# A selective-scan batch with merged scans, row statistics joined on GpSimd, C's rows held in SBUF and B's fetched twice

## The chip, the cores and the metric

The kernel runs on one core of a Trainium2 chip. The metric is the device time of one execution in microseconds (us). The engines are named as the profile names them: PE (TensorE matmul, with its weight loads PEld), DVE (VectorE), ACT (ScalarE), POOL (GpSimd) and SP (SyncE, whose queue issues most DMAs).

## The reference, cut to what matters

Sixteen batches of 512 rows of 128 features go through a Mamba-like layer and a feed-forward layer, each between layer norms with a residual.

```python
def step(h, inp):                       # per batch, 512 steps, 256 channels x 16 states
    dt_t, u_t, B_t, C_t = inp
    A_bar = jnp.exp(dt_t[..., None] * A)
    h = A_bar * h + dt_t[..., None] * B_t[:, None, :] * u_t[..., None]
    y = jnp.sum(h * C_t[:, None, :], axis=-1)
    return (h, y)
...
x_dbl = x_conv @ W_x
dt_low, B_mat, C_mat = jnp.split(x_dbl, [DT_RANK, DT_RANK + D_STATE], axis=-1)
delta = jax.nn.softplus(dt_low @ W_dt + b_dt)
y = _selective_scan(x_conv, delta, A, B_mat, C_mat, D)
y = y * _silu(z)
return residual + y @ W_out
...
h = jax.nn.silu(_tlin(x, w1_w, w1_s)) * _tlin(x, w2_w, w2_s)
h = jax.nn.gelu(_tlin(h, h1_w, h1_s), approximate=False)
h = jax.nn.gelu(_tlin(h, h2_w, h2_s), approximate=False)
return _tlin(h, w3_w, w3_s)
...
x = x + _layernorm(_L0_attn_ref(_layernorm(x, axis=-1), ...), axis=-1)
x = x + _layernorm(_L0_ffn_ref(_layernorm(x, axis=-1), ...), axis=-1)
```

## The kernel before, in words

**Tiling.** A batch's 256 channels are two halves (c = 0, 1) of 128 partitions, and its 512 time steps lie along the columns. For each of 16 states n and each half c there is one recurrence over 512 columns; such a pair is a chunk, 32 per batch.

**One chunk.** ACT writes the decay exp(a*delta) into a PSUM bank of `ring` (`decays`, L331; three banks). POOL multiplies du = delta*u by the row of B for this state, broadcast over the partitions (`inputs`, L632), for both halves at once: 128x1024 into one slot of `state` (eight slots). DVE runs the recurrence in place over the bank (`scans`, L799, one instruction for 512 columns), and multiplies by C's row into `state` (`products`, L812). PE adds these products into the two y banks by transposing matmuls (`units`, `add_y`, L1020). After the 16 states DVE gates y with silu(z) (`gate`, L824).

**B and C.** The 32 rows of B and C of a batch are stored to HBM (`store_rows`, L281) and fetched back broadcast to all partitions, two rows (512 KB) at a time: `b_wide` and `c_wide` have two such slots each. The loads stand in SP's one queue, each behind a wait for the use that frees its slot.

**Norms.** For each of four norms per batch (pre, o1, x2, fin) DVE takes the statistics of four row tiles (`bn_stats`, L783) and joins each tile's two partial statistics (`bn_aggr`, L788); POOL makes 1/sqrt of them in a few operations on 128x4 (`root` L644 to L652, `pre_root` L663 to L677).

**Softplus.** delta is made on ACT from Abs, Relu, Exp, Ln and Silu, and joined on DVE by `take_series` (L867) and `deltas` (L877); `delta_u` (L885) makes du once per batch. `skips` (L427) scales x_conv by D on ACT for PE to add.

**Feed-forward.** Two first layers, two 512x512 layers with Gelu and a last one run on PE one to two batches behind; where a layer's input is split in two parts, ACT writes the upper one by a second Gelu (`first_gelus_upper`, L520) and POOL the difference (`lower_first_gelus`, L740).

**Order.** Each engine runs a hand-written list, `step(s)`, once per batch; the lists are unrolled for the first and last batches and run as a loop of two batches between. Nothing reorders them: an engine that waits holds all that stands behind. A step has work of five batches (s+2 to s-3).

Of the kernel before, what the change touches and what calls it, by code (L numbers as in the profile page):

```python
# [5 lines left out]
F32 = mybir.dt.float32  # L6
# [11 lines left out]
P = 128  # L18
# [8 lines left out]
H_SLOTS = 8  # L27
B_GROUP = 2
B_SLOTS = 2
B_GROUPS = NS // B_GROUP  # L30
CHUNKS = NS * DC
RING = 3
ROOT_STEPS = {"pre": 8, "o1": 4, "x2": 3, "fin": 4}
# [43 lines left out]
def ring_wait(b, q):  # L77

    if q >= RING:
        return b * CHUNKS + q - RING + 1  # L80
    return (b - 1) * CHUNKS + max(r for r in range(CHUNKS) if r % RING == q) + 1


def mamba_ffn(nc, x, ident_d, norm_w, norm_b, w_ssm_d, w_z_d, conv_w_d, conv_b, w_x_d, w_dt_d, b_dt,
# [6 lines left out]
    with ctx:  # L91
# [21 lines left out]
        s1, s2, hs1, hs2 = (sb(n, [P, HC]) for n in ("s1", "s2", "hs1", "hs2"))  # L113
# [10 lines left out]
        skip_p = sb("skip_p", [P, DC, SEQ])  # L124
# [4 lines left out]
        state = sb("state", [P, H_SLOTS, DC, SEQ])  # L129
        b_wide = sb("b_wide", [P, B_SLOTS, B_GROUP, SEQ])  # L130
        c_wide = sb("c_wide", [P, B_SLOTS, B_GROUP, SEQ])
# [14 lines left out]
        x_conv = sb("x_conv", [P, DC, SEQ])  # L146
        yg_t = sb("yg_t", [P, DC, SEQ])
        sp_abs = sb("sp_abs", [P, DC, SEQ])
# [8 lines left out]
        nmean, vn, r2, nmean_x2 = (sb(n, [P, TT]) for n in ("nmean", "vn", "r2", "nmean_x2"))  # L157
# [3 lines left out]
        y_ps = [ctx.enter_context(nc.psum_tensor(f"y{c}", [P, TT, P], F32)) for c in range(DC)]  # L161
        ring = [ctx.enter_context(nc.psum_tensor(f"ring{k}", [P, SEQ], F32)) for k in range(RING)]
        work = [ctx.enter_context(nc.psum_tensor(f"work{k}", [P, SEQ], F32)) for k in range(3)]
        NORMED, DBL, PROJECT, ROWS, LAST, RESULT = 1, 2, 0, 2, 2, 1
        CONV, GATE, DELTA, GATED = (1, 2), (0, 0), (0, 1), (0, 2)
        FIRST, FIRST2 = (2, 0, 2, 0), (2, 0, 1, 2)
        SECOND, THIRD = (0, 2, 0, 1), (0, 2, 1, 2)
# [6 lines left out]
        c_loaded = [sem(f"c_loaded{s}") for s in range(B_SLOTS)]  # L174
# [7 lines left out]
        skip_ready, skip_added = sem("skip_ready"), sem("skip_added")  # L182
# [4 lines left out]
        delta_ready, du_ready = sem("delta_ready"), sem("du_ready")  # L187
# [34 lines left out]
        def _(sp):  # L222
            def b_groups(s, ahead, groups):

                if not s.has(ahead):
                    return
                b = s.i + ahead
                for g in groups:
                    if g == 0:
                        sp.wait_ge(rows_stored, (b + 1) * 16)  # L230
                        stand(sp, sp_passed)
                    wait(sp, input_ready, b * NS + (g - B_SLOTS + 1) * B_GROUP)
                    stand(sp, sp_passed)
                    rows = bc_rows[s.slot(ahead), 0, g * B_GROUP:(g + 1) * B_GROUP, :]
                    sp.dma_start(b_wide[:, g % B_SLOTS, :, :], rows.partition_broadcast(P)).then_inc(b_loaded[g % B_SLOTS], 16)

            def c_groups(s, ahead, groups):
# [4 lines left out]
                for g in groups:  # L242
# [48 lines left out]
            def step(s):  # L291
                c_groups(s, 0, [1])
                b_groups(s, 0, [2, 3])
                store_out(s, -3)
                c_groups(s, 0, [2])
                b_groups(s, 0, [4])
                c_groups(s, 0, [3])
                load_residual(s, 0)
                b_groups(s, 0, [5])
                store_rows(s, 1)  # L300
                c_groups(s, 0, [4, 5])
                b_groups(s, 0, [6, 7])
                load_x(s, 2)
                c_groups(s, 0, [6])
                b_groups(s, 1, [0])
# [11 lines left out]
        def _(act):  # L317
# [101 lines left out]
            def skips(s, ahead, chunks):  # L419

                if not s.has(ahead):
                    return
# [869 lines left out]
```

## Time and profile before

| | us |
|---|---|
| median of 3 runs | 1318.68 (1312.5 to 1319.32) |
| the profiled execution | 1314.98 |
| its span, first to last instruction | 1313.2 |
| mean granted TensorE clock | 0.942 of full |

| engine | busy us | share of the span |
|---|---|---|
| DVE | 1127.8 | 86% |
| ACT | 1125.8 | 86% |
| PE | 1060.7 | 81% |
| POOL | 944.7 | 72% |

A busy share is an average over the span. The head (the first scan comes at 65.92) and the tail behind the last scan have other limits than the sixteen steps between. A row of the timeline gives start, duration, engine, line, operation, result and operands, and in brackets the idle time before it and what ended that. Two instructions of one engine can overlap in such rows by some 0.05 to 0.1 us, so the time between two starts is what an instruction costs its queue.

### The profile page before, as it was taken

How to read it: one execution, taken by the hardware profiler on the slowest of the kernel's cores; microseconds unless marked ns; L12 is line 12 of the kernel's file. 1: busy time of each engine (PE TensorE's matmuls, PEld its weight loads, DVE VectorE, ACT ScalarE, POOL GpSimd, SP SyncE). 2: the span in 40 equal slices, each digit the busy share in tenths (PEclk: the TensorE clock that was granted, in tenths of full speed). 3: DMA queues.
4: the chain of work that ended last, by engine and by line, in shares of the span. 5: the costliest groups of instructions: out<-in, count | busy, mean ns of one | idle time of the engine just before them, and what ended most of it. 6: DMA issues, size and time to landing. Idle time of an engine off the chain costs nothing. (4 is left out here: it accounts for less than half of the span.)

```text
span 1313.2 us, 18840 instructions
## 1 busy us (share of the span) xinstructions
PE 1060.7 (81%) x4673; PEld 674.9 (51%) x4673; DVE 1127.8 (86%) x1722; ACT 1125.8 (86%) x1497; POOL 944.7 (72%) x855
## 2 busy tenths in 40 slices
PE   0374789898888989898888989888888989886875
PEld 0143456465545546465655546564555646564633
DVE  0389999999999999999999999999999999999620
ACT  2676798999898999999899898989899899987765
POOL 4275868878777778878777878877777878867322
PEclk9776899999999999999999999999999999997988
DMA  3233433334343443334333433433333333433100
GB/s 132 74 126 133 139 137 121 122 121 145 100 130 116 135 137 129 123 121 143 104 126 108 145 123 122 129 130 110 120 123 127 128 128 118 137 132 105 43 0 18
DMA packets 66323, 152.95 MB, mean 116 GB/s; under 512 B 6896, under 2 KB 32176, under 8 KB 65968
## 3 DMA queue, kind: packets, MB, share of 16 engines
q1 hardware_dynamic: 64496, 148.89, 33.7%
q10 hardware_dynamic: 1728, 3.04, 0.6%
q14 instruction: 73, 0.60, 0.1%
q8 instruction: 26, 0.43, 0.1%
HBM read 146.67 MB, written 5.24 MB: 116 GB/s over the span
## 5 line engine op out<-in xcount | busy, mean ns | idle before, releaser
L799 DVE TENSOR_TENSOR_SCAN ring<-ring,state 128x512 f32<-128x512 f32 x512 | 622.4, 1222 | 38.3 <-ACT ring L331 37.4
L632 POOL TENSOR_TENSOR state<-du,b_wide 128x1024 f32<-128x1024 f32 x256 | 600.9, 2368 | 30.4 <-DVE du L885 10.5
L331 ACT ACTIVATE ring<-delta,a_neg 128x512 f32<-128x512 f32 x512 | 345.2, 685 | 71.1 <-DVE state L812 64.4
L812 DVE TENSOR_TENSOR state<-ring,c_wide 128x512 f32<-128x512 f32 x512 | 343.3, 679 | 3.6 <-issue 0.7
L1020 PE MATMUL y<-ident,state 128*128 128x128 f32 x2048 | 268.3, 283 | 18.3 <-DVE state L812 18.3
L1020 PEld LDWEIGHTS y<-ident,state 128*128 128x128 f32 x2048 | 243.3, 146 | 73.3 <-DVE state L812 38.6
L1035 PE MATMUL work<-hid_a,h 128*128 128x512 f32 x512 | 236.6, 612 | 37.9 <-ACT delta L449 36.4
L320 ACT ACT_TABLE_LOAD x149 | 191.2, 1283 | 19.4 <-DMA skip<-in_skip 16.8
L740 POOL TENSOR_TENSOR hid_b_lo<-whole,hid_b_hi 128x512 fp32r<-128x512 f32 x64 | 94.5, 1486 | 121.4 <-ACT hid_b_hi L520 104.3
L1035 PEld LDWEIGHTS work<-hid_a,h 128*128 128x128 f32 x512 | 96.8, 196 | 155.7 <-issue 153.6
L1110 PE MATMUL work<-xn_t,w_conv 128*128 128x512 f32 x256 | 116.7, 599 | 0.0
L1058 PE MATMUL work<-hid_b_hi,h_hi 128*128 128x512 f32 x256 | 79.4, 434 | 24.4 <-issue 24.4
L1058 PE MATMUL work<-xf_hi,w_hi 128*128 128x512 f32 x128 | 61.6, 481 | 31.2 <-DVE xf_lo L859 10.4
L1110 PEld LDWEIGHTS work<-xn_t,w_conv 128*128 128x128 f32 x256 | 49.6, 194 | 54.4 <-issue 53.1
L1058 PE MATMUL work<-hid_b_lo,h_hi 128*128 128x512 f32 x256 | 77.4, 428 | 0.0
L1058 PEld LDWEIGHTS work<-hid_b_hi,h_hi 128*128 128x128 f32 x256 | 45.4, 197 | 34.8 <-issue 28.4
L1035 PE MATMUL work<-hid_a,w 128*128 128x512 f32 x128 | 58.7, 601 | 4.4 <-ACT hid_a L531 4.4
L531 ACT ACTIVATE hid_a<-work,hs 128x512 f32<-128x512 f32 x64 | 41.8, 686 | 22.9 <-PE work L1058 22.6
L1058 PEld LDWEIGHTS work<-hid_b_lo,h_hi 128*128 128x128 f32 x256 | 53.1, 208 | 13.4
L509 ACT ACTIVATE whole<-work,hs 128x512 f32<-128x512 f32 x64 | 43.9, 686 | 15.2 <-POOL hid_b_lo L740 9.1
L644 POOL TENSOR_SCALAR ve_fin<-mv_fin 128x4 f32<-128x4 f32 x16 | 3.2, 198 | 73.6 <-DVE mv_fin L788 73.6
L1058 PEld LDWEIGHTS work<-xf_hi,w_hi 128*128 128x128 f32 x128 | 25.4, 199 | 57.2 <-issue 37.3
(101 smaller groups left out, 1478.1 us busy)
## 6 DMA issues: line engine op xcount, KB each, us to landing
b_wide<-bc_rows SPq DMA_DIRECT2D x128, 512.0 KB, 3.9
c_wide<-bc_rows SPq DMA_DIRECT2D x128, 512.0 KB, 3.7
x_in<-in_x SPq DMA_DIRECT2D x16, 256.0 KB, 4.2
x_res<-in_x SPq DMA_DIRECT2D x16, 256.0 KB, 3.0
out<-out_t SPq DMA_DIRECT2D x16, 256.0 KB, 3.5
state<-in_h ACTq DMA_DIRECT2D x1, 1024.0 KB, 5.6
h<-in_h ACTq DMA_DIRECT2D x1, 1024.0 KB, 10.4
bc_rows<-dbl SPq DMA_DIRECT2D x16, 64.0 KB, 1.6
```

What stands on the lines that cost most here:

```text
L320: nc.scalar.preload_act_table_set("natural_log_exp_and_others")
L331: nc.scalar.activation(ring[q % RING][:, :], delta[:, s.slot(ahead), c, :], ACT.Exp, scale=a_neg[:, c, n:n + 1]).then_inc(decay_ready, 1)
L509: nc.scalar.activation(whole[:, o % 2, :], work[SECOND[o]][:, :], ACT.Gelu, scale=hs1[:, o:o + 1]).then_inc(g1_ready, 1)
L531: nc.scalar.activation(hid_a[:, o, :], work[THIRD[o]][:, :], ACT.Gelu, scale=hs2[:, o:o + 1]).then_inc(g2_ready, 1)
L632: nc.gpsimd.tensor_tensor(state[:, n % H_SLOTS, :, :], du[:, s.slot(ahead), :, :], b_wide[:, g % B_SLOTS, k:k + 1, :].to_broadcast([P, DC, ...
L740: nc.gpsimd.tensor_tensor(hid_b_lo[:, o, :], whole[:, o % 2, :], hid_b_hi[:, o, :].bitcast(F32), ALU.subtract).then_inc(lo_ready, 1)
L799: nc.vector.tensor_tensor_scan(ring[q % RING][:, :], ring[q % RING][:, :], state[:, n % H_SLOTS, c, :], 0.0, ALU.mult, ALU.add).then_inc(s ...
L812: nc.vector.tensor_tensor(state[:, n % H_SLOTS, c, :], ring[q % RING][:, :], c_wide[:, g % B_SLOTS, k, :], ALU.mult).then_inc(prod_ready, 1)
L1020: done = mm(y_ps[c][:, t, :], rows[:, c, t * P:(t + 1) * P], ident[:, :], is_transpose=True, start=first and t == 0, stop=last, skip_group ...
L1035: done = mm(bank[:, :], w[:, k, o * P:(o + 1) * P], rows[:, k, :], start=k == 0, stop=k == HC - 1)
L1058: done = mm(bank[:, :], w[name][:, k, o * P:(o + 1) * P], rows[:, k, :], start=part == 0 and k == 0, stop=part == len(parts) - 1 and k == ...
L1110: done = mm(work[CONV[c]][:, :], w_conv[:, k, c * P:(c + 1) * P], xn_t[:, k:k + SEQ], start=k == 0, stop=k == TAPS - 1)
```

## The change

- **Merged scans.** A unit is now one half c and two neighbouring states, and its two recurrences stand one behind the other in 1024 columns: one scan (`scans`) and one product for both. So that the second does not go on from the first, `cut_decays` sets the first column of delta to 1e18, whose decay is zero; the rates are kept away from zero. `ring` is two slots of two banks. The order is all of c = 0, then all of c = 1, so one y bank serves both halves and c = 0 is gated halfway.
- **B and C.** Each half needs all rows of B and C. C's eight pairs are kept in SBUF for the batch (`c_wide` has eight slots); B's are fetched for each half, 16 loads per batch into two slots. `state` has six slots of 1024 columns.
- **Norms.** `bn_aggr` goes from DVE; `moments` on POOL joins the even and odd statistics of `bn_stats` for all four tiles at once, in eight operations on 128x4 where one (`ve`) stood.
- **ACT.** The skip scaling goes; PE multiplies x_conv by a diagonal matrix of D instead (`add_skip`). The upper half of the first Gelu is a copy of its result. The softplus works in place in `du` and `sp_u`.
- All five lists are written anew.

```diff
-H_SLOTS = 8
+H_SLOTS = 6
...
-RING = 3
+RING = 2
...
-        c_wide = sb("c_wide", [P, B_SLOTS, B_GROUP, SEQ])
+        c_wide = sb("c_wide", [P, PAIRS, B_GROUP, SEQ])
...
+                for k in units:
...
+                    wait(sp, input_ready, b * UNITS + k - B_SLOTS + 1)
...
+                    sp.dma_start(b_wide[:, k % B_SLOTS, :, :], rows.partition_broadcast(P)).then_inc(b_loaded[k % B_SLOTS], 16)
...
-            def skips(s, ahead, chunks):
...
-                    nc.scalar.activation(hid_b_hi[:, o, :], work[SECOND[o]][:, :], ACT.Gelu,
-                                         scale=hs1[:, o:o + 1]).then_inc(g1hi_ready, 1)
+                    nc.scalar.activation(hid_b_hi[:, o, :], whole[:, o % 2, :], ACT.Copy).then_inc(g1hi_ready, 1)
...
+                    nc.gpsimd.tensor_tensor(state[:, k % H_SLOTS, :, :],
+                                            du[:, s.slot(ahead), c:c + 1, :].to_broadcast([P, B_GROUP, SEQ]),
+                                            b_wide[:, k % B_SLOTS, :, :], ALU.mult).then_inc(input_ready, 1)
...
+            def moments(norm, b):
+
+                done, base = rstd_done[norm], b * ROOT_STEPS[norm]
+                even, odd = bn[norm][:, :, 0:3], bn[norm][:, :, 3:6]
+                mean_2, var, between = mv[norm][:, :, 0], mv[norm][:, :, 1], ve[norm][:, :]
+                pool.wait_ge(stats_done[norm], (b + 1) * TT)
+                nc.gpsimd.tensor_tensor(between, even[:, :, 1], odd[:, :, 1], ALU.subtract).then_inc(done, 1)
+                nc.gpsimd.tensor_tensor(mean_2, even[:, :, 1], odd[:, :, 1], ALU.add).then_inc(done, 1)
+                nc.gpsimd.tensor_tensor(var, even[:, :, 2], odd[:, :, 2], ALU.add).then_inc(done, 1)
+                pool.wait_ge(done, base + 1)
+                stand(pool, pool_passed)
+                nc.gpsimd.tensor_scalar(between, between, 0.5, 1.0, ALU.mult, ALU.mult).then_inc(done, 1)
...
-                    nc.vector.bn_aggr(mv[norm][:, t, :], bn[norm][:, t, :]).then_inc(done, 1)
...
+                    row = ring[k % RING][:, :, :].rearrange("p j t -> p (j t)")
+                    nc.vector.tensor_tensor_scan(row, row, state[:, k % H_SLOTS, :, :].rearrange("p j t -> p (j t)"),
+                                                 0.0, ALU.mult, ALU.add).then_inc(scan_done, 1)
...
+                    nc.vector.tensor_tensor(state[:, k % H_SLOTS, :, :], ring[k % RING][:, :, :],
+                                            c_wide[:, k % PAIRS, :, :], ALU.mult).then_inc(prod_ready, 1)
...
+            def cut_decays(s, ahead):
...
+                    nc.vector.memset(delta[:, s.slot(ahead), :, 0:1], BIG).then_inc(delta_ready, 1)
```

**Three places in the order.** The first is POOL, at the norm x2 (`ve_x`, `rstd_x` and `mv_x` are its statistics, L632 and L627 the inputs of the recurrence). Before:

```order
L632 TENSOR_TENSOR state<-du,b_wide 128x1024 [waits y_added,b_loaded1,du_ready]
L644 TENSOR_SCALAR ve_x<-mv_x 128x4 [waits stats_x2,xf_ready]
L646 TENSOR_TENSOR rstd_x<-ve_x,mhalf 128x4 [waits rstd_x2]
L652 TENSOR_SCALAR nmean_x<-mv_x 128x4
L720 TENSOR_SCALAR o<-x,nmean_x,rstd_x 128x128 [waits rstd_x2,x2_ready]
```

The same place on POOL now:

```order
L637 TENSOR_TENSOR ve_x<-bn_x 128x4 [waits stats_x2,xf_ready]
L638 TENSOR_TENSOR mv_x<-bn_x 128x4
L639 TENSOR_TENSOR mv_x<-bn_x 128x4
L642 TENSOR_SCALAR ve_x<-ve_x 128x4 [waits rstd_x2]
L645 TENSOR_SCALAR mv_x<-mv_x 128x4 [waits rstd_x2]
L647 TENSOR_TENSOR ve_x<-ve_x 128x4 [waits rstd_x2]
L649 TENSOR_TENSOR mv_x<-mv_x,ve_x 128x4 [waits rstd_x2]
L652 TENSOR_SCALAR ve_x<-mv_x 128x4 [waits rstd_x2]
L663 TENSOR_TENSOR rstd_x<-ve_x,mhalf 128x4 [waits rstd_x2]
L669 TENSOR_SCALAR small<-mv_x 128x4
L627 TENSOR_TENSOR state<-du,b_wide 128x1024 [waits y_added,b_loaded0,du_ready]
L735 TENSOR_SCALAR o<-x,small,rstd_x 128x128 [waits rstd_x2,x2_ready]
```

Seven more operations stand between the statistics and their use, five of the eight behind a wait for POOL's own; an input has moved in ahead of the normed rows. The second place is SP, in the second half of a step (L249 and L235 are C's and B's loads, L281 the store of the next batch's rows). Before:

```order
L235 DMA b_wide<-bc_rows 128x1024 [waits input_ready]
L281 DMA bc_rows<-dbl 32x512 [waits dbl_ready,input_ready,prod_ready]
L249 DMA c_wide<-bc_rows 128x1024 [waits prod_ready] x2
L235 DMA b_wide<-bc_rows 128x1024 [waits input_ready] x2
L262 DMA x_in<-in_x 128x4x128 [waits xh_ready,xl_ready]
```

SP now, from the store of rows on (L285; L253 and L239 are C's and B's loads):

```order
L285 DMA bc_rows<-dbl 32x512 [waits dbl_ready,input_ready,prod_ready]
L239 DMA b_wide<-bc_rows 128x1024 [waits input_ready]
L253 DMA c_wide<-bc_rows 128x1024 [waits rows_stored,prod_ready]
L239 DMA b_wide<-bc_rows 128x1024 [waits input_ready]
L253 DMA c_wide<-bc_rows 128x1024 [waits prod_ready]
```

B's loads for units 11 to 15 stand singly, each but the first behind a load of the next batch's C that waits for a product of DVE; the load of x_in has moved ahead of the store. The third place is DVE, at the end of a step, where delta and du of the next batch are made. Before:

```order
L867 SCALAR_TENSOR_TENSOR du<-sp_abs,du 128x1024 [waits ln_ready,tail_ready]
L799 SCALAR_TENSOR_TENSOR ring<-ring,state 128x512 [waits input_ready,decay_ready]
L812 TENSOR_TENSOR state<-ring,c_wide 128x512 [waits c_loaded0,scan_done]
L877 TENSOR_TENSOR delta<-delta,du 128x1024 [waits relu_ready,series_done]
L799 SCALAR_TENSOR_TENSOR ring<-ring,state 128x512 [waits input_ready,decay_ready]
L812 TENSOR_TENSOR state<-ring,c_wide 128x512 [waits c_loaded1,scan_done]
L885 TENSOR_TENSOR du<-delta,x_conv 128x1024 [waits xconv_ready,delta_ready]
```

DVE now (L813 is the merged scan, L824 the product, L915 the gated products of the feed-forward layer, L879, L889 and L897 what L867, L877 and L885 were):

```order
L813 SCALAR_TENSOR_TENSOR ring<-ring,state 128x1024 [waits input_ready,decay_ready]
L915 SCALAR_TENSOR_TENSOR hid_a<-work,scales,whole 128x512 [waits l4_ready,sg_ready,u2_ready] x2
L879 SCALAR_TENSOR_TENSOR du<-sp_u,du 128x1024 [waits ln_ready,tail_ready]
L824 TENSOR_TENSOR state<-ring,c_wide 128x1024 [waits c_loaded4,scan_done]
L889 TENSOR_TENSOR delta<-delta,du 128x1024 [waits relu_ready,series_done]
L813 SCALAR_TENSOR_TENSOR ring<-ring,state 128x1024 [waits input_ready,decay_ready]
L897 TENSOR_TENSOR du<-delta,x_conv 128x1024 [waits xconv_ready,summed]
L824 TENSOR_TENSOR state<-ring,c_wide 128x1024 [waits c_loaded5,scan_done]
```

The three operations stand closer together, between units 12 and 13 of the recurrence.

## Rows read from the trace of the kernel before

**Rows 1.** The page, part 1: busy us, share of the span, instructions

```profile
PE 1060.7 (81%) x4673; PEld 674.9 (51%) x4673; DVE 1127.8 (86%) x1722; ACT 1125.8 (86%) x1497; POOL 944.7 (72%) x855
```

**Rows 2.** Busy by stretch: us, then PE, PEld, DVE, ACT, POOL, clock, DMA

```profile
602.78:677.90 75.12, 65.95 (x292) 42.70 (x292) 70.69 (x108) 68.20 (x92) 58.41 (x54) 0.95 0.38 125
```

**Rows 3.** Waits: who for whom, us in total, times, longest us

```profile
POOL hid_b_lo L740 <- ACT hid_b_hi L520: 104.3, 19, 11.5
...
DVE ring L799 <- ACT ring L331: 37.4, 64, 3.3
```

**Rows 4.** Timeline, DVE: the delta*u product of the third and the fifteenth batch

```profile
195.27 1.81 DVE L885 TENSOR_TENSOR du<-delta,x_conv 128x1024 f32<-128x1024 f32 x1
...
1088.85 1.80 DVE L885 TENSOR_TENSOR du<-delta,x_conv 128x1024 f32<-128x1024 f32 x1
```

**Rows 5.** Line L885: its durations and its first and last start

```profile
L885 DVE TENSOR_TENSOR du<-delta,x_conv x16: 1211/1806/1823, 59.1 to 1161.0; 128x1024 f32<-128x1024 f32 x16
```

**Rows 6.** Timeline, DVE, in the middle of the span

```profile
602.78 1.22 DVE L799 TENSOR_TENSOR_SCAN ring<-ring,state 128x512 f32<-128x512 f32 x1
603.91 0.67 DVE L812 TENSOR_TENSOR state<-ring,c_wide 128x512 f32<-128x512 f32 x1
604.50 1.22 DVE L799 TENSOR_TENSOR_SCAN ring<-ring,state 128x512 f32<-128x512 f32 x1
...
618.49 1.22 DVE L799 TENSOR_TENSOR_SCAN ring<-ring,state 128x512 f32<-128x512 f32 x1
619.75 0.69 DVE L812 TENSOR_TENSOR state<-ring,c_wide 128x512 f32<-128x512 f32 x1
...
633.55 1.21 DVE L867 SCALAR_TENSOR_TENSOR du<-sp_abs,du 128x1024 f32<-128x1024 f32 x1
634.68 1.22 DVE L799 TENSOR_TENSOR_SCAN ring<-ring,state 128x512 f32<-128x512 f32 x1
```

**Rows 7.** Groups by line and form: count, busy us, mean ns, idle us before

```profile
L320 ACT ACT_TABLE_LOAD x149 | 191.2, 1283 | 19.4 <-DMA skip<-in_skip 16.8
...
L427 ACT ACTIVATE skip_p<-x_conv,skip 128x512 f32<-128x512 f32 x32 | 21.2, 709 | 0.0
...
L788 DVE BATCH_NORM_AGGREGATE mv_o<-bn_o 128x2 f32<-128x6 f32 x64 | 8.1, 165 | 2.1 <-DVE mv_o L788 1.5
```

**Rows 8.** Timeline, POOL: six inputs, and three operations of pre's root

```profile
609.46 14.01 POOL L632 TENSOR_TENSOR state<-du,b_wide 128x1024 f32<-128x1024 f32 x6
...
627.46 0.20 POOL L668 TENSOR_TENSOR vn<-mv_pre,rstd_pre 128x4 f32<-128x4 f32 x1
627.74 0.20 POOL L670 TENSOR_TENSOR vn<-vn,rstd_pre 128x4 f32<-128x4 f32 x1
628.13 0.19 POOL L673 TENSOR_SCALAR vn<-vn 128x4 f32<-128x4 f32 x1 [0.20 <-POOL vn L670]
```

**Rows 9.** Line L235, B's load: time from issue to landing

```profile
DMA to landing us min/median/max: 3.3/3.9/5.8
```

**Rows 10.** The page, part 3, first queue: packets, MB, share of 16 engines

```profile
q1 hardware_dynamic: 64496, 148.89, 33.7%
```

**Rows 11.** Timeline, POOL and DVE, around the delta*u product

```profile
637.03 2.95 POOL L740 TENSOR_TENSOR hid_b_lo<-whole,hid_b_hi 128x512 fp32r<-128x512 f32 x2 [5.04 <-ACT hid_b_hi L520]
...
639.25 1.82 DVE L885 TENSOR_TENSOR du<-delta,x_conv 128x1024 f32<-128x1024 f32 x1
640.37 1.82 POOL L740 TENSOR_TENSOR hid_b_lo<-whole,hid_b_hi 128x512 fp32r<-128x512 f32 x1 [0.39 <-issue]
```

**Rows 12.** Timeline of the head: POOL's xh, ACT's xn_t, DVE's first scan

```profile
27.05 1.75 POOL L683 TENSOR_SCALAR xh<-x_in,nmean,r 128x128 f32<-128x128 f32 x4
...
30.07 0.78 ACT L382 ACTIVATE xn_t<-work,nb,nw 128x512 f32<-128x512 f32 x1 [6.14 <-PE work L1049]
...
65.92 1.23 DVE L799 TENSOR_TENSOR_SCAN ring<-ring,state 128x512 f32<-128x512 f32 x1 [0.57 <-ACT ring L331]
```

**Rows 13.** Timeline, POOL: a wait for B's load in the first batch

```profile
102.46 6.97 POOL L632 TENSOR_TENSOR state<-du,b_wide 128x1024 f32<-128x1024 f32 x3 [2.06 <-DMA b_wide<-bc_rows]
```

More of the change, by code:

```diff
@@ L222, in _, with b_groups @@
         def _(sp):
-            def b_groups(s, ahead, groups):
+            def b_groups(s, ahead, units):
                 if not s.has(ahead):
@@ L417, in copy_x_dbl @@
                 nc.scalar.activation(dbl[:, :], work[DBL][0:RANK + 2 * NS, :], ACT.Copy).then_inc(dbl_ready, 1)
-            def skips(s, ahead, chunks):
-                if not s.has(ahead):
-                    return
-                b = s.i + ahead
-                for c in chunks:
-                    act.wait_ge(xconv_ready, b * DC + c + 1)
-                    wait(act, skip_added, b)
-                    nc.scalar.activation(skip_p[:, c, :], x_conv[:, c, :], ACT.Copy,
-                                         scale=skip[:, c:c + 1]).then_inc(skip_ready, 1)
             def softplus_abs(s, ahead, chunks):
@@ L436, in softplus_abs @@
                     act.wait_ge(dtp_ready, b * DC + c + 1)
-                    wait(act, delta_ready, b)
-                    nc.scalar.activation(sp_abs[:, c, :], work[DELTA[c]][:, :], ACT.Abs,
+                    wait(act, input_ready, (b - 1) * UNITS)
+                    nc.scalar.activation(du[:, s.slot(ahead), c, :], work[DELTA[c]][:, :], ACT.Abs,
                                          bias=bdt[:, c:c + 1]).then_inc(abs_ready, 1)
@@ L779, in stats, with scans @@
             def stats(norm, b, rows):
-                done, per = stats_done[norm], 2 * TT
-                for t in range(TT):
-                    nc.vector.bn_stats(bn[norm][:, t, :], rows[:, t, :]).then_inc(done, 1)
                 wait(dve, rstd_done[norm], b * ROOT_STEPS[norm])
                 for t in range(TT):
-                    dve.wait_ge(done, b * per + t + 1)
-                    stand(dve, dve_passed)
-                    nc.vector.bn_aggr(mv[norm][:, t, :], bn[norm][:, t, :]).then_inc(done, 1)
-            def scans(s, ahead, chunks):
+                    nc.vector.bn_stats(bn[norm][:, t, :], rows[:, t, :]).then_inc(stats_done[norm], 1)
+            def scans(s, ahead, units):
                 if not s.has(ahead):
@@ L1014, in steps, with add_y @@
             def steps(split):
-                def add_y(rows, first, last):
-                    for c in range(DC):
-                        for t in range(TT):
-                            done = mm(y_ps[c][:, t, :], rows[:, c, t * P:(t + 1) * P], ident[:, :], is_transpose=True,
-                                      start=first and t == 0, stop=last, skip_group_check=True)
+                def add_y(rows, last):
+                    for t in range(TT):
+                        done = mm(y_ps[:, t, :], rows[:, t * P:(t + 1) * P], ident[:, :], is_transpose=True,
+                                  start=False, stop=last, skip_group_check=True)
                     return done
@@ L1042, in add_skip @@
                     b = s.i + ahead
-                    pe.wait_ge(skip_ready, (b + 1) * DC)
-                    wait(pe, gated, b * DC)
-                    add_y(skip_p, True, False).then_inc(skip_added, 1)
+                    pe.wait_ge(xconv_ready, b * DC + c + 1)
+                    wait(pe, gated, b * DC + c)
+                    for t in range(TT):
+                        done = mm(y_ps[:, t, :], x_conv[:, s.slot(ahead), c, t * P:(t + 1) * P], skip_diag[:, c, :], start=t == 0,
+                                  stop=False, skip_group_check=True)
+                    done.then_inc(skip_added, 1)
                 def turn(bank, rows):
```

519 lines of the change are left out of this document (253 added, 266 removed).

## The prediction

> **What bounds the kernel now.** I read the page's busy shares first [rows 1]: DVE and ACT are level at 86%, GpSimd (POOL) has 72%. A share over the whole span mixes head and tail, so the next view is one whole step (one batch through the recurrence) in the middle [rows 2]: of 75.12 us DVE is busy 70.69, ACT 68.20, POOL 58.41. The step is therefore DVE's work plus 4.4 us in which DVE waits, mostly for a decay from ACT [rows 3]: ring<-ring (the scan) waits 37.4 us for ACT over the span. The reader should see that both engines would have to give way for a gain, and that POOL has some 16 us to spare. From one delta*u product (L885, once per batch) to the next, 195.27 to 1088.85 is twelve steps [rows 4], so a full step takes 74.47 us; 59.1 us lie before the first such product, 136.2 us are the next two steps, 72.2 us the last step, and 152.2 us follow it, from the first and last starts of L885, 59.1 and 1161.0 [rows 5]. These pieces make the span of 1313.2 us.
>
> **DVE, part by part.** 32 scans and 32 products of 512 columns become 16 of 1024. A scan of 512 has the next instruction 1.13 us behind it (602.78 to 603.91), a product 0.59 us (603.91 to 604.50), and the 1024-column series operation 1.13 us (633.55 to 634.68) [rows 6]. So a product's cost beyond its columns is 2 x 0.59 - 1.13 = 0.05 us, and joining two saves that: 16 x 0.05 for the products and, taking the same for scans (a merged scan is then 2.21 us; no row shows one), 16 x 0.05. Sum 1.6 us; the ends are 0 and, at 0.13 us per join, 4. That 0.13 is what a product pays when it stands directly behind its own scan, 618.49 to 619.75 being 1.26 [rows 6]; it is paid some seven times a step in the new order and some five in the old, which I cost at 0.2. The 16 aggregations leave DVE: 16 x 0.165 = 2.6 us by their mean [rows 7], less where one starts before the other ends; I take 2.0. A memset of two columns is added, 0.1. DVE: 70.7 - 1.6 - 2.0 + 0.3 = 67.4 us.
>
> **ACT.** The 32 decays stay. Two skip scalings go (0.709 each by duration [rows 7], about 1.2 in the queue), and one of 17 table loads (1.28 [rows 7]); the four second Gelus become copies, which I cost the same. ACT: 68.2 - 2.5 = 65.7 us. The skip on TensorE becomes eight true matmuls; they stand behind waits for the gate and ahead of a unit that DVE finishes a scan later, so I cost them at nothing. If that cover is gone, eight matmuls of the kind of project_out's cost about 1 us on the path to the gate.
>
> **GpSimd, which gets the work.** Its 16 inputs keep their shape (14.01 us for six, 2.33 each [rows 8]). Each of four norms gets seven more operations on four columns. Such operations start 0.28 us apart even where each needs the one before (627.46 to 627.74), and 0.39 where a separate wait instruction stands between (627.74 to 628.13) [rows 8]. So 28 x 0.28 + 12 x 0.11 = 9.2 us a step. Now 58.4 us are busy, of which about 1 is lock (below); the gaps between its present small operations are about 1. New: 58.4 + 9.2 = 67.6 us, the longest queue of the three.
> The Trainium skill (GPSIMD Engine Reference, 4.1 Engine selection) puts elementwise work on VectorE since GpSimd takes about twice as long. By that factor the joins would cost GpSimd twice the 2.0 us that DVE gives up, and its queue would be 62.4 us and no bound; by [rows 8] they cost four to five times as much, and the sum goes by the rows.
>
> **B's second fetch.** B has still two slots, but a slot now serves one unit, not two. The load for unit k is issued when unit k-2 has been multiplied. Landing takes 3.3 to 5.8 us, median 3.9 [rows 9]; with 0.2 us for SP about 4.1. What GpSimd has to do in between covers it, except where units follow closely: unit 7 (an input and the add of x2, 2.33 + 1.25 = 3.6) waits 0.5, units 11 and 15 (one input, 2.33) wait 1.8 each, unit 10 about 0. Sum 4.1 us a step; ends 2 (landing at 3.3) and 13 (at 5.8 throughout). B loads from unit 12 on also stand behind a C load on SP that waits for a product of DVE; unit 15's is let go by product 11, some 16 us before scan 15, so that is covered. C's loads land up to half a batch early and cost nothing; all loads together go from 16 to 24 of 512 KB a step. q1's share of 33.7% [rows 10] would become about half, so there is room.
>
> **A lock between DVE and GpSimd.** The product L885 takes 1.21 us alone and 1.81 as a rule [rows 5]. The rows show why [rows 11]: it starts at 639.25 while hid_b_lo runs (two from 637.03, 2.95 us, so until 639.98) and ends 1.09 us after that; the next hid_b_lo, started at 640.37, ends 1.12 us after the DVE product. Each waits for the other whole. The other two DVE operations with both operands in SBUF, L867 and L877, meet an idle or just starting GpSimd today (L867 takes 1.21 [rows 6]). In the new order all three come where GpSimd multiplies units 13 to 15 almost without a pause. Ends: 0 (they fall into its waits for B) and 3 x 1.13 = 3.4 us for GpSimd; I take half, 1.7, since one of three falls into the wait for unit 15. DVE loses 0 to 2.3 us each time (the rest of an input); I take 2 in all.
> The Trainium skill (SBUF — State Buffer, Who interferes with whom) says that a VectorE instruction with two SBUF inputs and a GpSimd instruction that reads SBUF exclude each other, the first to issue holding the port to its end. By that rule all three may hit; that case is among the rivals.
>
> **The sum.** GpSimd 67.6 + 4.1 + 1.7 = 73.4, so a step of 73.5 us against 74.47; DVE has 67.4 + 2 and ACT 65.7, both inside it. The first batch starts earlier: today its normed rows xh are written on GpSimd only at 27.05, behind the weights' lower halves, and ACT's xn_t follows at 30.07 [rows 12]. In the new order xh stands ahead of those; ACT then ends its weights and a table load near 24 and the conv chain follows with fewer loads. 6 us are the difference of xn_t, 3 more the second load of batch 1 that no longer sits behind the store of B and C rows: first product at 50. First step 61 instead of some 66 (no joins for o1, x2 and fin yet; 14 scans, 13 products and today's 6.8 us from the product to the first scan, 59.1 to 65.92 [rows 5, 12], make 57 on DVE), second 69.5, last step 71 (no more joins of pre). After the last product DVE's step is 3 us shorter, but the joins of o1, x2 and fin lie on the closing chain with 9.2 / 4 = 2.3 us each, half of it behind ACT's queue: 153. Together 50 + 61 + 69.5 + 12 x 73.5 + 71 + 153 = 1286.5 us, with 1.8 us around the span 1288.3 for the profiled execution, against its own 1314.98. The median of the runs lies 0.28% above that execution, so 1292 us.
>
> **The rivals.**
> 1. GpSimd's new work falls wholly into its slack and DVE stays the bound. For it: its 15 us of waits, 104.3 us of them over the span for hid_b_hi [rows 3], and the new order takes these multiplications into the next step. Then a step is 67.4 + 2 + today's 4.4 of waits - about 1.8 for the decays, 72.0: 1292 - 14 x 1.5 = 1271 us. Against it: GpSimd's own sum is already above 72.
> 2. B's fetch becomes the bound, slower than before. Place: units 7, 10, 11 and 15 on GpSimd. With C's load in flight at the same time landing may go to 4.9, and the waits become 1.5 + 1.0 + 2.8 + 2.8, with unit 3 8.4 us instead of 4.1: 14 x 4.3 = 60 us, 1352. It decides from a landing of about 4.5 us. For it: GpSimd waits 2.06 us for b_wide once today [rows 13], and 5.8 is the longest landing [rows 9]. Against it: the loads of units 7, 10 and 11 have no C load ahead of them.
> 3. All three locks hit. 1.7 us more on GpSimd: 14 x 1.7 = 24 us, 1316 us, no change. For it: [rows 11]; against it the waits for B that they can fall into.
>
> **How the numbers follow.** Forecast (1278 to 1309) 0.45, rival 1 0.25, rival 3 0.14, rival 2 0.16. A difference of less than 0.5%, 6.6 us, is about what a measurement of this kernel can't tell from none: faster is below 1312. The first two cases are faster, 0.70; the third the same, 0.14; the second rival slower, 0.16. The range goes from 1258 (rival 1 with half of the 4.4 us of waits gone as well) to 1332 (landing at 4.6): some 0.08 below and 0.12 above.
>
> **What would show it.** In the profile after: POOL's busy share the highest of the three, near 68 us of a step; POOL waiting for b_wide at units 11 and 15, about 1.8 us each; DVE waiting for POOL's state rather than ACT's ring; the small operations 0.28 us apart; merged scans near 2.2 us; L867's and L877's successors longer than 1.21; the first scan near 57. Wrong would be: DVE without waits for POOL (rival 1), landings of b_wide above 4.5 (rival 2), or a ring of two slots that makes DVE wait for decays more than today.

## The result, and the profile after

The changed kernel takes 1266.8 us (median; 1262.85 to 1270.45), 0.9633 of the kernel before (95% interval 0.9603 to 0.9663): 3.7% faster. The forecast was 1292 us. Its profiled execution has a span of 1268.5 us. The page's part 1 and its first queue:

```profile
PE 1070.3 (84%) x4801; PEld 686.0 (54%) x4801; DVE 1098.3 (87%) x972; ACT 1078.6 (85%) x1452; POOL 1039.1 (82%) x1303
...
q1 hardware_dynamic: 82928, 216.01, 51.0%
```

Against [rows 1], POOL has gained 94 us of work, DVE has lost 30 and ACT 47; four engines now stand within five points of each other. The queue's share is about half, as forecast from [rows 10].

The line of the delta*u product (now L897; durations in ns, first and last start, as [rows 5]): it starts at 50.9 in the first batch and takes 1.2 us everywhere, where it took 1.8.

```profile
L897 DVE TENSOR_TENSOR du<-delta,x_conv x16: 1201/1202/1224, 50.9 to 1111.8; 128x1024 f32<-128x1024 f32 x16
```

DVE's timeline has it in the third and the fifteenth batch, as [rows 4], at:

```profile
186.14 1.20 DVE L897 TENSOR_TENSOR du<-delta,x_conv 128x1024 f32<-128x1024 f32 x1
...
1042.11 1.20 DVE L897 TENSOR_TENSOR du<-delta,x_conv 128x1024 f32<-128x1024 f32 x1
```

The twelve steps between take 71.33 us each, against 74.47 before. They are not alike: ten take 69.4 to 70.8 (median of all twelve 70.4) and two take 77.4 and 76.1. Busy time by stretch, as [rows 2], of an ordinary step and of the long one behind it:

```profile
536.72:606.79 70.07, 64.02 (x292) 40.41 (x292) 68.36 (x61) 64.28 (x88) 65.01 (x82) 0.98 0.58 196
606.79:684.19 77.40, 68.42 (x312) 43.29 (x311) 68.58 (x61) 65.94 (x91) 64.76 (x82) 0.96 0.53 171
```

In the ordinary step DVE is busy 68.4 of 70.1 us. POOL seems to have 5 us left, but the timeline of its queue shows otherwise. The joins and root of o1, then its three waits of the step, each for B:

```profile
559.08 0.20 POOL L637 TENSOR_TENSOR ve_o<-bn_o 128x4 f32<-128x4 f32 x1
559.24 0.20 POOL L638 TENSOR_TENSOR mv_o<-bn_o 128x4 f32<-128x4 f32 x1
...
559.99 0.20 POOL L647 TENSOR_TENSOR ve_o<-ve_o 128x4 f32<-128x4 f32 x1
560.27 0.20 POOL L649 TENSOR_TENSOR mv_o<-mv_o,ve_o 128x4 f32<-128x4 f32 x1
560.66 0.20 POOL L652 TENSOR_SCALAR ve_o<-mv_o 128x4 f32<-128x4 f32 x1 [0.20 <-POOL mv_o L649]
...
562.48 4.67 POOL L627 TENSOR_TENSOR state<-du,b_wide 128x1024 f32<-128x1024 f32 x2
...
568.84 2.36 POOL L627 TENSOR_TENSOR state<-du,b_wide 128x1024 f32<-128x1024 f32 x1 [0.45 <-DMA b_wide<-bc_rows]
...
584.68 2.37 POOL L627 TENSOR_TENSOR state<-du,b_wide 128x1024 f32<-128x1024 f32 x1 [1.55 <-DMA b_wide<-bc_rows]
...
603.95 2.93 POOL L627 TENSOR_TENSOR state<-du,b_wide 128x1024 f32<-128x1024 f32 x1 [0.36 <-DMA b_wide<-bc_rows]
```

Between its small operations the engine is not counted as busy, but nothing else of its list can run there: from 559.08 to 562.48 they hold the queue for 3.40 us. POOL waits for another engine or a load only three times, 2.4 us; the other 67.7 us of the step its queue is occupied. So DVE (68.4 busy, 1.5 waiting for ACT and PE) and POOL (67.7 + 2.4) end level, and the view of busy time alone would not have told it.

The lock between the two (of two such instructions, one on each engine, the second does its work only when the first has ended), as [rows 11], from the timeline of both engines:

```profile
597.93 5.65 POOL L627 TENSOR_TENSOR state<-du,b_wide 128x1024 f32<-128x1024 f32 x2
598.76 2.61 DVE L879 SCALAR_TENSOR_TENSOR du<-sp_u,du 128x1024 f32<-128x1024 f32 x1
...
602.43 2.24 DVE L889 TENSOR_TENSOR delta<-delta,du 128x1024 f32<-128x1024 f32 x1
...
606.79 1.20 DVE L897 TENSOR_TENSOR du<-delta,x_conv 128x1024 f32<-128x1024 f32 x1
606.87 2.73 POOL L698 TENSOR_SCALAR xh<-x_in,small 128x128 f32<-128x128 f32 x4
```

L879 and L889 take 1.23 and 1.22 us in the head (at 48.41 and 49.67, beside an idle POOL), 2.61 and 2.24 here; POOL's two inputs take 5.65 instead of 4.68, and its four xh operations 2.73 instead of the 1.75 of [rows 12].

The waits, as [rows 3]: in the steps DVE still waits for ACT's decays most (29.3 us over the whole span, 37.4 before), and for POOL's states it waits once, 2.3 us.

```profile
DVE ring L813 <- ACT ring L342: 29.3, 30, 4.0
```

### The profile page after: what moved, and what is told of

It is laid out like the page before. It is cut to its first block and busy times, and to the rows that moved or that the text cites. A ratio compares the mean times of both kernels' runs of the same rounds, so it can differ in the third digit from the quotient of the medians.

```text
span 1268.5 us, 18492 instructions
## 1 busy us (share of the span) xinstructions
PE 1070.3 (84%) x4801; PEld 686.0 (54%) x4801; DVE 1098.3 (87%) x972; ACT 1078.6 (85%) x1452; POOL 1039.1 (82%) x1303
## 5 line engine op out<-in xcount | busy, mean ns | idle before, releaser
L627 POOL TENSOR_TENSOR state<-du,b_wide 128x1024 f32<-128x1024 f32 x256 | 620.5, 2432 | 94.3 <-DMA b_wide<-bc_rows 45.9
L813 DVE TENSOR_TENSOR_SCAN ring<-ring,state 128x1024 f32<-128x1024 f32 x256 | 585.6, 2288 | 31.8 <-ACT ring L342 29.3
L342 ACT ACTIVATE ring<-delta,a_neg 128x512 f32<-128x512 f32 x512 | 335.9, 682 | 53.4 <-DVE state L824 51.9
L824 DVE TENSOR_TENSOR state<-ring,c_wide 128x1024 f32<-128x1024 f32 x256 | 311.8, 1218 | 4.4
L1030 PE MATMUL work<-hid_a,h 128*128 128x512 f32 x512 | 244.7, 629 | 13.3 <-ACT xn_t L393 12.1
L755 POOL TENSOR_TENSOR hid_b_lo<-whole,hid_b_hi 128x512 fp32r<-128x512 f32 x64 | 80.7, 1268 | 42.6 <-ACT hid_b_hi L525 28.0
L1056 PE MATMUL work<-hid_b_lo,h_hi 128*128 128x512 f32 x256 | 70.9, 399 | 0.0
L514 ACT ACTIVATE whole<-work,scales 128x512 f32<-128x512 f32 x64 | 43.9, 686 | 29.6 <-PE work L1030 29.2
L1056 PE MATMUL work<-xf_lo,w_hi 128*128 128x512 f32 x128 | 52.0, 407 | 0.0
L879 DVE SCALAR_TENSOR_TENSOR du<-sp_u,du 128x1024 f32<-128x1024 f32 x16 | 38.1, 2382 | 15.7 <-ACT sp_u L477 15.7
```

Of the source, the lines that this page charges most:

```text
L342: nc.scalar.activation(ring[k % RING][:, j, :], delta[:, s.slot(ahead), c, :], ACT.Exp, scale=a_neg[:, c, n:n + 1]).then_inc(decay_ready, 1)
L514: nc.scalar.activation(whole[:, o % 2, :], work[SECOND[o]][:, :], ACT.Gelu, scale=hs1[:, o:o + 1]).then_inc(g1_ready, 1)
L627: nc.gpsimd.tensor_tensor(state[:, k % H_SLOTS, :, :], du[:, s.slot(ahead), c:c + 1, :].to_broadcast([P, B_GROUP, SEQ]), b_wide[:, k % B_S ...
L755: nc.gpsimd.tensor_tensor(hid_b_lo[:, o, :], whole[:, o % 2, :], hid_b_hi[:, o, :].bitcast(F32), ALU.subtract).then_inc(lo_ready, 1)
L813: nc.vector.tensor_tensor_scan(row, row, state[:, k % H_SLOTS, :, :].rearrange("p j t -> p (j t)"), 0.0, ALU.mult, ALU.add).then_inc(scan_ ...
L824: nc.vector.tensor_tensor(state[:, k % H_SLOTS, :, :], ring[k % RING][:, :, :], c_wide[:, k % PAIRS, :, :], ALU.mult).then_inc(prod_ready, 1)
```

## The experiments

All ratios are to the kernel before, timed together with each version; the changed kernel's is 0.9633 (0.9603 to 0.9663), and 0.01 is 13 us. An ordinary step is the median of the twelve distances between the third and the fifteenth start of the delta*u product (L897 in the changed kernel).

### Which engine sets the step

**Joins back on DVE (e1)**, in all four norms, each of DVE's four row tiles again with its own aggregation:

```diff
-                moments(norm, b)
...
+                    nc.vector.bn_aggr(mv[norm][:, t, :], bn[norm][:, t, :]).then_inc(done, 1)
```

> The joining of the row statistics goes back from GpSimd (POOL) to the 16 aggregations on VectorE (DVE), everything else stays as in the changed kernel. Theory A (DVE sets the step of the changed kernel, POOL has slack): DVE gets back 16 aggregations, between 2.0 us a step (what my sum took for them) and 3.4 (0.84 for one norm's four in the trace of the kernel before), so 14 steps make the time 28 to 48 us longer, about 1300. Theory B (POOL sets the step, as forecast): POOL loses the joins, some 6 us a step, and the time falls by 30 us or more, until DVE stops it.

1269.33 us, ratio 0.9662 (0.9607 to 0.9717): no difference from the changed kernel that can be told, against both theories. DVE is now busy 839.48 of the 862.22 us from 187.10 to 1049.32, 97%, and what it waits for ACT's decays has fallen from 16.2 to 0.6 us (who for whom, us, times, longest, 186 to 1030 us; the changed kernel, then e1):

```profile
DVE ring L813 <- ACT ring L342: 16.2, 20, 3.6
...
DVE ring L798 <- ACT ring L342: 0.6, 2, 0.4
```

Moving the joins to POOL had passed the limit from one engine to the other at the same height.

**More work on POOL (e2, e3)**, three and six power operations a step:

```diff
+                    nc.gpsimd.tensor_tensor(pad[:, nth, :], ve[norm][:, :], mhalf[:, :], ALU.pow).then_inc(pad_done, 1)
                 if norm in shift:
```

> GpSimd (POOL) gets three more power operations on four columns a step (one behind the root of each of o1, x2 and fin), 1.07 us each, written to a tile that nobody reads: 3.2 us a step. Theory A (DVE sets the step): in an ordinary step of 70.4 us POOL is busy 64.5 and waits some 1.4 for B and 1.1 between its own small operations, so about 3.4 us are left and the load fits: 0 to 10 us longer in all, 2 of them on the closing chain. Theory B (POOL sets the step): 14 x 3.2 = 45 us longer.

> The same with six such operations, 6.4 us a step. Theory A: the slack of 3.4 us is used up and the rest shows, about 3 us a step, 40 us longer in all. Theory B: 14 x 6.4 = 90 us longer.

1315.62 us (ratio 1.0015, 0.9984 to 1.0045) and 1364.95 us (1.039, 1.0328 to 1.0452): the ordinary step becomes 73.2 and 76.8 us, +2.9 and +6.4 for 3.2 and 6.4 us of work. POOL has no slack; theory A falls. But ACT now waited longer for the shifts of the norms (1.1 and 4.9 us in the changed kernel), so the cost could be this wait alone (rows of e2: who for whom, us, times, longest, 180 to 1030 us):

```profile
ACT out_t L359 <- POOL shift_fin L672: 19.5, 11, 2.2
ACT o L359 <- POOL shift_o L672: 15.3, 11, 1.5
```

**The same work behind the shift (e5):**

```diff
                     nc.gpsimd.tensor_scalar(nmean_x2[:, :], mv[norm][:, :, 0], 0.0, -0.5, ALU.add, ALU.mult).then_inc(done, 1)
+                    nc.gpsimd.tensor_tensor(pad[:, nth, :], ve[norm][:, :], mhalf[:, :], ALU.pow).then_inc(pad_done, 1)
```

> The same three extra power operations of GpSimd (POOL), 3.2 us a step, but each behind the last small operation of its norm instead of ahead of the shift, so that ScalarE (ACT), which waits for the shift of o1 and of fin, waits no longer than in the changed kernel. Theory C (in the runs with more POOL work it was the delay of the shift that cost, since ACT's wait for it rose from 7.7 to 35 us over the span): 0 to 12 us longer than the changed kernel. Theory D (POOL's own queue is full: in the step 536.72 to 606.79 it waits for nothing but B, 2.4 us in all): 14 x 3.2 = 45 us longer, about 1312.

1302.73 us, ratio 0.9892 (0.9847 to 0.9937): 34 us over the changed kernel, three quarters of theory D's 45 and far from theory C's 0 to 12; the ordinary step is 73.2, as in e2. So the queue is full. Part of the cost may still be the shift: ACT waits 12.3 and 5.3 us for it here, and the two places differ by 16 us (0.0123). TensorE's granted clock is no rival for the ordinary step: between 180 and 600 us it was 0.99 in the changed kernel, 0.96 in e2 and 0.98 in e5, and e2 and e5 have the same ordinary step.

**More work on DVE (e4)**, 2.4 us a step:

```diff
+PADDED = (2, 5, 8, 11)
...
+                    if k in PADDED:
+                        wait(dve, pad_done, b * len(PADDED) + PADDED.index(k))
+                        nc.vector.tensor_tensor(pad[:, :], ring[k % RING][:, 0, :], c_wide[:, k % PAIRS, 0, :],
+                                                ALU.mult).then_inc(pad_done, 1)
```

> VectorE (DVE) gets four more products of 512 columns a step, ahead of the products of units 2, 5, 8 and 11, 0.6 us each, written to a tile that nobody reads: 2.4 us a step. Theory A (DVE sets the step): 14 x 2.4 = 34 us longer, about 1300. Theory B (POOL sets the step): DVE waits absorb it, 0 to 5 us longer.

1283.9 us, ratio 0.9765 (0.97 to 0.983): 17 us more, between the theories. Its ordinary step is 71.3, +0.9: the 1.7 us that DVE had left took the rest.

### The parts of the change

**Scans and products in halves again (e9)**, the products in the same way:

```diff
-                    row = ring[k % RING][:, :, :].rearrange("p j t -> p (j t)")
...
+                    for j in range(B_GROUP):
+                        row = ring[k % RING][:, j, :]
+                        done = nc.vector.tensor_tensor_scan(row, row, state[:, k % H_SLOTS, j, :], 0.0, ALU.mult, ALU.add)
```

> The 16 merged scans and the 16 merged products of VectorE (DVE) are issued as 32 of 512 columns each again; ring, slots, semaphores and order stay as in the changed kernel. My sum priced the merge at 1.6 us of DVE a step (0 to 4). Theory E (DVE and POOL are level, and DVE work costs about a third to a half of itself, as four more products of 2.4 us a step made 17 us): 6 to 14 us longer than the changed kernel. If DVE alone set the step: 14 x 1.6 = 22 us longer. If POOL alone did: no change.

1275.37 us, ratio 0.9706 (0.966 to 0.9753): some 10 us, the ordinary step 71.0 us for 70.4. This is what merging alone is worth here, loosely, as the two intervals just touch.

**B fetched once (e8):**

```diff
+                    if k >= PAIRS:
+                        sp.sem_inc(b_loaded[k % B_SLOTS], 16)
+                        continue
```

> B's second fetch is left out: units 8 to 15 multiply with what the two slots hold, so that part of the states is computed from other rows of B. Eight loads of 512 KB a step are gone. If POOL alone set the step: its waits for B, 2.4 us in an ordinary step, go, 14 x 2.4 = 34 us less. Theory E (DVE and POOL are level): DVE, 68.4 us busy of 70.1, stops it, 7 to 20 us less, 1247 to 1260.

1256.75 us, ratio 0.9536 (0.9504 to 0.9567): 13 us less, step 69.3. Of POOL's 2.4 us of waits 1.1 come through; DVE, with 1.7 us left, is the likely next limit (busy 67.3 of the 69.3 us from 500.00). So the second fetch is on the path and costs about 1%.

**No lock, by order (e6):**

```diff
                 take_series(s, 1)
-                products(s, 0, [12])
                 deltas(s, 1)
-                scans(s, 0, [13])
                 delta_u(s, 1)
+                products(s, 0, [12])
+                scans(s, 0, [13])
...
-                inputs(s, 0, [12])
+                inputs(s, 0, range(12, 15))
                 pre_root(s, 2)
-                inputs(s, 0, range(13, 16))
+                inputs(s, 0, [15])
```

> VectorE (DVE) runs the three operations with both operands in SBUF (L879, L889, L897) one behind the other, and GpSimd (POOL) has its small operations of the pre norm at that time, behind input 14 instead of behind input 12. In the changed kernel L879 and L889 take 2.6 and 2.2 us instead of 1.2, and three POOL operations there take 2.2 us longer together. Theory E (DVE and POOL are level and both set the step): both lose over 2 us a step, 14 x 2 = 28 us less, about 1238. If only POOL set the step: the same or a little less gain, with DVE waiting for POOL's state. If the locks lay beside the path: no change, 1267.

1297.34 us, ratio 0.9851 (0.9818 to 0.9885): 29 us slower, against every theory. POOL's timeline shows why:

```profile
612.59 2.35 POOL L627 TENSOR_TENSOR state<-du,b_wide 128x1024 f32<-128x1024 f32 x1 [2.69 <-DMA b_wide<-bc_rows]
614.91 1.18 POOL L637 TENSOR_TENSOR ve_pre<-bn_pre 128x4 f32<-128x4 f32 x1
616.05 0.20 POOL L638 TENSOR_TENSOR mv_pre<-bn_pre 128x4 f32<-128x4 f32 x1
616.20 1.24 POOL L639 TENSOR_TENSOR mv_pre<-bn_pre 128x4 f32<-128x4 f32 x1
617.41 0.19 POOL L642 TENSOR_SCALAR ve_pre<-ve_pre 128x4 f32<-128x4 f32 x1
617.63 1.09 POOL L645 TENSOR_SCALAR mv_pre<-mv_pre 128x4 f32<-128x4 f32 x1
```

Three of the small operations take 1.1 to 1.2 us instead of 0.2, one for each DVE operation: POOL still loses 2.9 us to the lock. DVE loses less, 1.0 us in place of 2.4: L879 takes 2.23 us (at 613.80), L889 and L897 1.22 and 1.25. The last of the three inputs in a row has waited 2.69 us for B, and product 12, now behind all three DVE operations, holds up ACT's decays (ACT waits 3.21 us for it at 619.84). So this run did not take the lock away, and its price stays untested.

### The loop's jump

The two long steps (606.79 and 754.59) begin where the loop jumps back the first and the second time. ACT's timeline at the first:

```profile
608.41 0.61 ACT L525 ACTIVATE hid_b_hi<-whole 128x512 fp32r<-128x512 f32 x1
613.65 1.28 ACT L330 ACT_TABLE_LOAD   x1 [4.62 <-issue]
```

"issue" is time in which ACT waits for nothing that the profile shows. At the second jump it is 3.63 us (to 760.00), at the third 2.26 (to 903.83), and the step there is not longer than the others (70.6). All steps written out, in the changed kernel (e7) and in the kernel before (e10):

```diff
-    with engine.Fori(LOOP_FROM // 2, LOOP_TO // 2) as pair:
-        step(Step(pair, 0))
-        step(Step(pair, 1))
+    for i in range(first, BATCH + BEHIND):
+        step(Step(i // 2, i % 2))
```

> All steps written out, no loop: the same instructions in the same order on every engine, without the jump back behind steps 7, 9 and 11. In the trace of the changed kernel the steps from 606.79 and from 754.59 are 77.4 and 76.1 us long, the other ten 69.4 to 71.7, and ACT stands still for 4.6 and 3.6 us at their start without any wait that the profile shows. If the jump is the cause: 12 us less, 1255. If something else is (the store of the output, a B load): no change.

> The kernel before with all steps written out, no loop. In the changed kernel this took 14 us off. If the jump costs only where the order of the changed kernel meets it (in the trace of the kernel before, ACT shows no standing still without a cause at the jumps): within 4 us of the kernel before. If the loop costs both kernels the same: 14 us less, 1302.

Changed kernel: 1253.35 us, ratio 0.9526 (0.9492 to 0.9559), 14 us less, with every one of the twelve steps between 69.8 and 70.7. Kernel before: 1310.59 us, ratio 0.9972 (0.994 to 1.0003), which may be nothing. The jump costs the changed kernel 1% that it hardly costs the other.
The Trainium skill (Runtime: NRT & Kernel Launch, Instruction fetch mechanics) says that a taken branch to code outside the window already fetched makes the engine fetch it by DMA before it goes on. The trace bears on it: in each of ACT's three standstills stand two 8 KB transfers of the instruction queue q14 (611.20 and 611.51 in the first), and ACT goes on 1.4 to 1.5 us after the second has ended. The kernel before has such a pair too (623.83 and 624.08) and no standstill of ACT. So e7 shows the loop's jump to be the cause of the long steps; that the fetch is what holds ACT is likely, not shown, and why the old order was spared was not tried.

### A faster version, and a slot that was not free

**Three slots for B, five for the states (e11)**, no loop:

```diff
-H_SLOTS = 6
+H_SLOTS = 5
-B_SLOTS = 2
+B_SLOTS = 3
```

> The changed kernel without the loop, with three slots for B instead of two, and, as SBUF has no room for both, five state slots instead of six. Theory E: POOL's waits for B, 2.4 us a step, go; leaving out the second fetch altogether made 10 us, so about 1243 against 1253 without the loop alone. If five state slots make POOL wait for the y matmuls instead: no gain, or a loss of up to 10 us.

1369.48 us, ratio 1.0427 (1.0379 to 1.0474), far worse than any case named. The state slots alone (e13):

```diff
-H_SLOTS = 6
+H_SLOTS = 5
```

> The changed kernel without the loop, with five state slots instead of six, B with its two slots. If the state slots made the loss of the run with three B slots (there POOL waited 94 us for the y matmuls between 180 and 1030 us, and 0.7 us over the whole span with six slots): about 1360 to 1375, as there. If the third B slot made it (b_wide landed 4.8 us after its issue there): within 10 us of the 1253 us without the loop alone.

1374.06 us, ratio 1.0424 (1.0383 to 1.0465): the state slots alone do it, and B's third slot gave nothing back. In e13 the line of POOL's inputs says what they wait for (us, times):

```profile
  PE y L1008: 132.9, 19
```

and the view of waits what ACT, behind them, waits for (us, times, longest):

```profile
ACT L509 <- POOL hid_b_lo L750: 113.0, 14, 8.5
```

PE frees a state slot late; its y matmuls stand in one queue with the layers. POOL, held there some 8 us once a step (8.22 ahead of its input at 596.85), has hid_b_lo behind it, and ACT waits for that. The ordinary step is 78.2 us, 8 more than with six slots and no loop (e7), where POOL's wait for y is 0.7 us over the span. The granted clock of TensorE fell too (0.94 between 180 and 600 us, 0.99 in e7); its part was not taken apart.

**Joins given back in part**, no loop: the pre norm (e12), then pre and fin (e14). Norms in AGGR go the way of e1.

```diff
+AGGR = ('pre', 'fin')
...
+                if norm in AGGR:
```

> The changed kernel without the loop, with the joining of the pre norm's statistics alone given back to VectorE (DVE; four aggregations) and the other three left on GpSimd (POOL). POOL loses some 1.6 us a step, DVE gets 0.4 to 0.8. Theory E (POOL full, DVE with 1.7 us left): 0.5 to 1 us a step less, 1240 to 1247 against 1253 without the loop alone. If DVE alone set the step: 6 to 11 us longer than that.

> The changed kernel without the loop, with the joins of the pre norm and of fin given back to VectorE (DVE), those of o1 and x2 left on GpSimd (POOL). POOL loses 3.1 us a step, DVE gets 0.8 to 1.6. With the pre norm alone the ordinary step fell from 70.25 to 69.2 us and the time to 1249.5. If the two engines are level there already: 1247 to 1256. If POOL is still the later: 1238 to 1245.

1249.47 us, ratio 0.9522 (0.9476 to 0.9567), and 1241.9 us, 0.9422 (0.9385 to 0.9458), the fastest version, 28 us (0.0211) under the changed kernel. The first is not told apart from no loop alone, though its step falls from 70.2 to 69.2; with two norms it is 69.2 as well, so what the second norm gave does not lie in the ordinary step (behind the last delta*u product e14 takes 153.2 us, e12 156.8), and DVE is busy 345.0 of 350 us (by stretch, columns as in [rows 2]):

```profile
500.00:850.00 350.00, 325.91 (x1517) 210.87 (x1516) 345.02 (x343) 328.85 (x451) 312.02 (x345) 0.99 0.60 195
```

There DVE is the bound; the limit has been passed back. A norm's four aggregations cost it little (e12, timeline: from 558.23 to the next start 558.56, 0.33 us):

```profile
558.23 0.41 DVE L810 BATCH_NORM_AGGREGATE mv_pre<-bn_pre 128x2 f32<-128x6 f32 x4
558.56 2.30 DVE L821 TENSOR_TENSOR_SCAN ring<-ring,state 128x1024 f32<-128x1024 f32 x1
```

## Why the prediction was right or wrong

**The sign held and POOL's full queue too; a size did not, and DVE was nearer than I said.** The forecast said that POOL's queue and its waits for B set the step; e2, e3, e5 and e8 bear that out. It put DVE 4 us inside that step; DVE stands level with it (e1, e4). The forecast step of 73.5 us was 70.1 in the trace, 71.3 with the jumps.

**The step that failed: 28 x 0.28 + 12 x 0.11 = 9.2 us for the joins.** Measured from first start to next start, o1's chain is 3.40 us (559.08 to 562.48), and without the seven new operations it took 1.82 in the kernel before (663.33 to 665.15): 1.6 more, and 1.7 for x2, 1.5 each for fin and pre, 6.3 in all. I priced every new operation by [rows 8], where each needs the one before (0.28). Four of the seven here don't: they start 0.15 to 0.16 us apart (559.08, 559.24). That is 0.5 of the 0.7 us too much for a norm. The rest is the separate waits: I paid 0.11 for three a norm, and only the one behind L649, which needs the operation just before, showed it (560.27 to 560.66). The trace of the kernel before has an independent pair too, in the very root of [rows 8], and I took the dearer rows for all. Its rows, o1's chain and this pair:

```profile
663.33 0.20 POOL L644 TENSOR_SCALAR ve_o<-mv_o 128x4 f32<-128x4 f32 x1 [4.14 <-DVE mv_o L788]
...
665.15 2.36 POOL L632 TENSOR_TENSOR state<-du,b_wide 128x1024 f32<-128x1024 f32 x1
...
626.22 0.19 POOL L664 TENSOR_SCALAR nmean<-mv_pre 128x4 f32<-128x4 f32 x1
626.37 1.01 POOL L666 TENSOR_TENSOR rstd_pre<-ve_pre,mhalf 128x4 f32<-128x4 f32 x1
```

The Trainium skill (GPSIMD Engine Reference, 4.1 Engine selection) gives GpSimd about twice VectorE's time for elementwise work with two inputs. Here one norm's join is 1.5 us against 0.33, over four times; seven small operations stand against four aggregations, which is not the same work on both engines, so the factor was no price for the joins, and the measurement decides.

**B's second fetch: 4.1 us forecast, 2.4 measured.** Units 7 (0.45 for 0.5) and 11 (1.55 for 1.8) came as worked out, with a landing of 3.8 us. Unit 15 waited 0.36 and not 1.8: inputs 13 and 14 were held by the lock 1 us longer, most of the difference, and the load landed meanwhile. I had used this overlap for the lock and not for the load.

**The lock: 1.7 us on POOL and 2 on DVE forecast; 2.5 and 2.4 measured.** POOL loses 1.0 at units 13 and 14, 0.6 at unit 15 and 1.0 at xh; DVE loses at L879 and L889; L897 came ahead of xh and lost nothing. Of DVE's 2.4 only 1.8 are new, since its 70.7 us held 0.6 of today's lock (L885, 1.82 for 1.21), which I did not take out. The Trainium skill (SBUF — State Buffer, Who interferes with whom) says that a VectorE instruction with two SBUF inputs and a GpSimd one that reads SBUF shut each other out to the end; 2.61 against 1.23 agrees.

**The sum, again.** POOL's own queue 65.2 in place of 67.6 (joins 2.9 less, the rest 0.5 more), B 2.4 for 4.1, lock 2.5 for 1.7: 70.1 for 73.4. The jumps, which no term held, add 13 us to two steps, 1 us to the mean.

**DVE and ACT** came at 68.4 (69.4 forecast) and 64.3 (65.7). The merge was sized about right: a unit takes 3.46 us from scan to scan merged (542.43 to 545.89) and 3.58 in e9's halves (547.77 to 551.35), 1.9 us a step for 1.6. The 16 aggregations had cost DVE more than the 2.0 us I took: by start to next start 0.34, 0.84, 0.88 and 0.42 us for the four norms (at 607.01, 622.30, 662.16 and 671.06 of the kernel before), 2.5 in all. Given back in the new order, a group costs 0.33 (pre in e12). With these sizes DVE's sum is 70.7 - 1.9 - 2.5 + 0.3 + 1.8 = 68.4.

**Head and end: 8 us too low.** The first product came at 50.9 (50), the first scan at 61.19 and not 57, since DVE's work on the weights and the memset that frees the decays stand between (to 57.17) and the decays come 4 us after; first step 63.5 (61), second 71.7 (69.5), last 69.7 (71), closing part 156.7 (153). Twelve steps came 26 us shorter than forecast and these pieces 8 longer, a span of 1268.5 for 1286.5. That the span is only 18 us off is partly luck: without the jumps (e7's step of 70.2) the twelve steps would have come 39 shorter, and 13 of jumps and 8 of head and end went the other way.

**Rivals.** The first (DVE bound, POOL hides, 1271) came nearest in time and is wrong as a mechanism: work on POOL is not hidden (e2, e5). The second has a real price (e8), but the landing stayed at its median of 3.8 us (longest 6.2 between 180 and 1030 us), not 4.9. The collisions of the third all happened, for 2.5 of its 3.4 us on POOL; the smaller sum had room for them.

**What was to show it.** POOL was not the highest in busy share (82% against 87%), and DVE did not wait for POOL's states but for ACT's ring, which was my sign for rival 1: the mark that I named was the wrong one. POOL's lateness seems to reach DVE through what ACT and PE need from it (shifts, the normed rows, hid_b_lo; with more work on POOL in e5 ACT waits 12.0 us for hid_b_lo between 186 and 1030 us, 3.4 in the changed kernel); this way was read from waits, not tested.

## What to carry to other kernels

Count an engine's queue by start to next start, gaps of dependent small operations included; busy share hid here that POOL was full. When two engines are level, moving work between them gains nothing unless the receiver has room: price it on both, and split it (two norms of four here) rather than move it whole. Slots between engines are part of the schedule: one state slot fewer cost 9%, the jumps of the loop 1%.

## What was unexpected of the hardware

- Independent GpSimd operations on 128x4 start 0.15 us apart, ones that need the one before 0.28, and 0.39 where a separate wait stands between as well (559.08 to 560.66).
- The lock holds even a four-column GpSimd operation: 1.1 to 1.2 us instead of 0.2 (e6). Making the GpSimd side small spares DVE (1.22 and 1.25 us in place of 2.24), but not GpSimd.
- A jump of the loop left ACT without work for 4.6, 3.6 and 2.3 us in the changed kernel; the steps at the first two are 6 to 7 us longer. Written out, they vanish.
